# A decoder layer: the feed-forward as three passes of TensorE in one block, and weight work moved behind the first batch

**Profile.** The page is one execution under the profiler, slowest core; times in us unless marked ns, Lnnn a source line. Parts: engine busy times, 40 slices in busy tenths (PEclk is TensorE's granted clock), DMA queues, the critical chain, the costliest instruction groups (busy, mean ns, idle before and its releaser), DMA issues. The chain is left out here.

```text
span 2966.7 us, 56245 instructions
## 1 busy us (share of the span) xinstructions
PE 2578.2 (87%) x19502; PEld 1807.9 (61%) x19502; DVE 2185.5 (74%) x3794; ACT 1148.7 (39%) x1744; POOL 620.6 (21%) x1266
## 2 busy tenths in 40 slices
PE   2899999999999999999999968999998766665999
PEld 2677777777777777777777754444443322224888
DVE  5666777767777767767667747877777999997665
ACT  2333333333333333333333322222222888884333
POOL 3333333333333333333333310000000000000000
PEclk9999999999999999999999979999999999997999
DMA  3001111000111001110001003333332777777997
GB/s 79 24 31 31 34 34 34 30 31 31 34 34 34 26 31 34 34 34 30 30 31 34 31 27 130 141 140 124 133 141 103 243 256 260 258 258 275 331 337 259
DMA packets 142219, 311.08 MB, mean 105 GB/s; under 512 B 19243, under 2 KB 59755, under 8 KB 142187
## 3 DMA queue, kind: packets, MB, share of 16 engines
q1 hardware_dynamic: 119147, 243.55, 24.8%
q10 hardware_dynamic: 23040, 67.12, 5.6%
HBM read 159.62 MB, written 150.99 MB: 105 GB/s over the span
## 5 line engine op out<-in xcount | busy, mean ns | idle before, releaser
L1150 PE MATMUL ps<-R,wh 128*128 (+1 forms) x1536 | 458.3, 380 | 14.7 <-DVE R L1078 14.7
L1399 PE MATMUL ps<-R,wh 128*128 (+1 forms) x768 | 245.8, 382 | 124.0 <-ACT du L1382 115.6
L1150 PE MATMUL ps<-R,wl 128*128 (+1 forms) x768 | 291.8, 380 | 0.0
L1150 PEld LDWEIGHTS ps<-R,wh 128*128 128x128 f16 x1536 | 150.6, 98 | 197.2 <-DVE R L1078 15.1
L956 PEld LDWEIGHTS ps<-V,expT 128*128 128x128 f32 x2048 | 252.2, 193 | 0.4 <-ACT expT L690 0.4
L956 PE MATMUL ps<-V,expT 128*128 128x34 f32 x2048 | 252.2, 268 | 0.1
L1545 PE MATMUL ps<-wh,eh 128*128 128x256 f16 x768 | 210.5, 274 | 30.5 <-DVE el L1526 30.5
L1117 ACT ACTIVATE gs<-ps 128x1024 f32<-128x1024 f32 x96 | 98.3, 1024 | 339.6 <-PE ps L1150 339.6
L1399 PEld LDWEIGHTS ps<-R,wh 128*128 128x128 f16 x768 | 75.3, 98 | 249.7 <-ACT du L1382 108.9
L690 ACT ACTIVATE expT<-ps 128x512 f32<-128x512 f32 x320 | 176.9, 601 | 116.3 <-PE ps L806 90.1
L1545 PE MATMUL ps<-wl,eh 128*128 128x256 f16 x768 | 210.4, 274 | 0.0
(11 more groups left out here) (219 smaller groups left out, 6025.0 us busy)
## 6 DMA issues: line engine op xcount, KB each, us to landing
gate_scratch<-gs ACTq DMA_DIRECT2D x96, 512.0 KB, 3.8
df<-gate_scratch SPq DMA_DIRECT2D x96, 512.0 KB, 4.0
product_scratch<-dp SPq DMA_DIRECT2D x96, 512.0 KB, 2.9
ef<-product_scratch SPq DMA_DIRECT2D x96, 512.0 KB, 6.2
xin<-in_x SPq DMA_DIRECT2D x64, 256.0 KB, 2.6
x_scratch<-x SPq DMA_DIRECT2D x64, 256.0 KB, 2.0
xn_scratch<-xn3T SPq DMA_DIRECT2D x128, 128.0 KB, 1.7
xf<-xn_scratch SPq DMA_DIRECT2D x64, 256.0 KB, 4.0
```

Of the source, the lines that this page charges most:

```text
L1150: last = nc.tensor.matmul(o, lhs[:, w, col:col + P], r[:, part, :], start=(k == 0 and q == 0), stop=(k == KC - 1 and q == 2))
L1399: last = nc.tensor.matmul(o, lhs[:, 1, col:col + P], x3[:, part, :], start=(k == 0 and pas == 0), stop=(k == KC - 1 and pas == 2))
```

**Starting point.**

| what | value |
| --- | --- |
| time, median of 3 | 2969.74 us |
| the profiled execution's own time, and its span | 2968.43 us, 2966.7 us |
| busy over the span: TensorE, VectorE, ScalarE, GpSimd | 87%, 74%, 39%, 21% |
| first transposes of the first batch | 60.92 us |
| VectorE on the feed-forward weights before that (six costliest groups) | 28.8 us |
| gate and up block, first and last matmul | 1787.8 to 2286.6 us |
| gate level and product block, first matmul, and VectorE's last reduction | 2295.4 us, 2693.32 us |

**Task.**

```python
def act_qdq(x):
    qmax = 2.0 ** (ACT_BITS - 1) - 1.0
    scale = jnp.maximum(jnp.max(jnp.abs(x)) / qmax, 1e-12)
    return jnp.clip(jnp.round(x / scale), -qmax - 1.0, qmax) * scale
...
x = act_qdq(x)
up = act_qdq(x @ lpbq_dequant(w_up).T)
gate = act_qdq(x @ lpbq_dequant(w_gate).T)
sig = fixed_qdq_u16(jax.nn.sigmoid(gate))
gate = act_qdq(gate * sig)
o = act_qdq(gate * up)
return o @ lpbq_dequant(w_down).T
...
x = x + _L0_attn_ref(_layernorm(x, axis=-1), L0_attn_Wqkv, L0_attn_Wout, L0_attn_bout)
x = x + _L0_xattn_ref(_layernorm(x, axis=-1), ctx_768, mask_BxS2_bf1, L0_xattn_Wq, L0_xattn_Wk, L0_xattn_Wv, L0_xattn_Wo)
x = x + _L0_ffn_ref(_layernorm(x, axis=-1), L0_ffn_w_gate, L0_ffn_w_up, L0_ffn_w_down)
```

**Modification.** The two feed-forward blocks (and the one in between) become one block with three passes over the chunks. The first pass projects gate, stores it and takes its maxima. The second projects up only for its maximum, while gate is loaded, quantised and multiplied by its sigmoid level, and stored as 16-bit levels. The third projects up again and multiplies it by the loaded levels. GpSimd gets the sigmoid levels and the low part of the tokens. Maxima over partitions go through two TensorE transposes instead of GpSimd's reduction. In the first block the first batch's norm and the attention weights come first, and the feed-forward weights are prepared inside the first and the last batches.

```diff
+    z_d = nc.dram_tensor("level_scratch", (NCH * FT // 2, P, 2 * CH), I16).ap()
...
             dve.wait_ge(g_c, 2)
+            dve.wait_ge(ld_x[0], 16)
+            stats(0, 0, xin[0])
+            aggregate(0, 0)
...
+            normalise(0, 0, xin[0], xn1)
+            for half in range(2):
+                dve.wait_ge(a_wa, half + 1)
+                cut = slice(half * WA // 2, (half + 1) * WA // 2)
+                vec.scalar_tensor_tensor(out=wal[:, cut], in0=wa[:, cut], scalar=WUP, in1=wah[:, cut], op0=ALU.mult,
+                                         op1=ALU.subtract).then_inc(v_wa, 1)
...
+                late = 2 if only(b, 0) else 1 if only(b, 1) else 0 if only(b, NB - 2) else None
                 if s:
+                    if late is not None:
+                        spread_levels(late)
...
+                    if late is not None:
+                        round_levels(late)
...
+                    for w in range(3):
+                        scale_levels(w)
...
+        gs = [sb(f"gs{j}", [P, 2, CH], F32) for j in range(NP)]
+        gf = [sb(f"gf{j}", [P, G], F32) for j in range(NP)]
+        gq = [sb(f"gq{j}", [P, G], I16) for j in range(NP)]
+        sq = [sb(f"sq{j}", [P, G], U16) for j in range(NP)]
+        gz = [sb(f"gz{j}", [P, G], I16) for j in range(NP)]
+        uq = [sb(f"uq{j}", [P, G], I16) for j in range(NP)]
+        halves = [xf[i][:].rearrange("p k c -> p (k c)").bitcast(I16) for i in range(2)]
+        zl = [halves[0][:, 0:G], halves[0][:, G:2 * G], halves[1][:, 0:G]]
...
+            def load_gate(n, j):
+                sp.wait_ge(st_s[j], 16 * (n + 1))
+                sp.dma_start(gf[j][:], (g_d[n])[:, G * j:G * (j + 1)]).then_inc(ld_g[j], 16)
...
+            def store_level(n, j):
+                sp.wait_ge(v_z, n * NP + j + 1)
+                sp.dma_start(z_d[n * NP + j], gz[j][:]).then_inc(st_z[j], 16)
+            def up_chunk(n):
+                for j in range(NP):
+                    sp.wait_ge(g_q, (n - 1) * NP + j + 1)
+                    load_gate(n, j)
+                    store_level(n - 1, j)
+            with sp.Fori(1, NCH) as n:
+                up_chunk(n)
...
+            def low_part(n, par):
+                gp.wait_ge(a_hi, n - 1)
+                r = of_chunk(n).rearrange("p n k s c -> p (n k) s c")
+                nc.gpsimd.tensor_tensor(r[:, :, 1, :], xf[par][:], r[:, :, 0, :], ALU.subtract).then_inc(g_lo, 1)
...
+            def sigmoid_levels(n, j):
+                gp.wait_ge(a_s, n * NP + j + 1)
+                if not isinstance(n, int):
+                    gp.wait_ge(v_z, (n - 1) * NP + j + 1)
+                nc.gpsimd.tensor_tensor(ready[:, j:j + 1], tick[:], tick[:], ALU.add)
+                nc.gpsimd.tensor_scalar(sq[j][:], gf[j][:], 65536.0, 65535.0, ALU.mult, ALU.min).then_inc(g_q, 1)
...
+            with dve.Fori(0, NCH) as n:
+                for j in range(NP):
+                    dve.wait_ge(a_f, n * NP + j + 1)
+                    vec.tensor_reduce(at(gtop, n * NP + j), gs[j][:], AX.XY, ALU.max)
+                    vec.tensor_reduce(at(gmax, n * NP + j), gs[j][:], AX.XY, ALU.max, apply_absolute_value=True).then_inc(v_g, 1)
+            dve.wait_ge(v_g, NU)
+            def up_maximum(u, j):
+                dve.wait_ge(p_f, NU + u + 1)
+                vec.tensor_reduce(at(umax, u), pair(j), AX.XY, ALU.max, apply_absolute_value=True).then_inc(v_u, 1)
+            def gate_level(n, j):
+                dve.wait_ge(g_q, n * NP + j + 1)
+                if not (isinstance(n, int) and n < 1):
+                    dve.wait_ge(st_z[j], 16 * n)
+                vec.scalar_tensor_tensor(out=gz[j][:], in0=sq[j][:], scalar=sc[:, CS:CS + 1], in1=gq[j][:],
+                                         op0=ALU.mult, op1=ALU.mult).then_inc(v_z, 1)
...
+            with dve.Fori(3, NCH) as n:
+                for j in range(NP):
+                    up_maximum(n * NP + j, j)
+                    gate_level(n - 2, j)
...
+            def reduce_product(u, j):
+                dve.wait_ge(v_p, u + 1)
+                vec.tensor_reduce(at(pmax, u), gs[j][:], AX.XY, ALU.max, apply_absolute_value=True).then_inc(v_m, 1)
+            def product(n, j):
+                dve.wait_ge(a_f, NU + n * NP + j + 1)
+                dve.wait_ge(ld_z[j], 16 * (n + 1))
+                if not (isinstance(n, int) and n == 0):
+                    dve.wait_ge(st_s[j], 16 * (NCH + n))
+                    dve.wait_ge(v_m, (n - 1) * NP + j + 1)
+                vec.tensor_tensor(gs[j][:].rearrange("p a c -> p (a c)"), zl[j], uq[j][:], ALU.mult).then_inc(v_p, 1)
...
+            def gate_chunk(n, par, use, first):
+                evacuate(n, 0, first)
+                if use is not None:
+                    scale_x(n + 2, par, use)
+                evacuate(n, 1, first)
+                if use is not None:
+                    integers(n + 2, par)
+                evacuate(n, 2, first)
+                if use is not None:
+                    high_part(n + 2, par)
...
+            def gate_levels(n, j):
+                act.wait_ge(ld_g[j], 16 * (n + 1))
+                if not isinstance(n, int):
+                    act.wait_ge(v_z, (n - 1) * NP + j + 1)
+                nc.scalar.activation(gq[j][:], gf[j][:], ACT.Copy, scale=sc[:, KG:KG + 1]).then_inc(a_q, 1)
+                act.wait_ge(a_q, n * NP + j + 1)
+                nc.scalar.activation(gf[j][:], gq[j][:], ACT.Sigmoid, scale=sc[:, SG:SG + 1]).then_inc(a_s, 1)
...
+            def up_levels(n, j):
+                act.wait_ge(p_f, 2 * NU + n * NP + j + 1)
+                if not isinstance(n, int):
+                    act.wait_ge(v_p, (n - 1) * NP + j + 1)
+                nc.scalar.activation(uq[j][:].rearrange("p (a c) -> p a c", a=2), pair(j), ACT.Copy,
+                                     scale=sc[:, KU:KU + 1]).then_inc(a_f, 1)
...
+            def project(n, w, j):
                 for m in range(2):
                     o = pair(j)[:, m, :]
                     for k in range(KC):
                         col = k * FT * P + (2 * j + m) * P
+                        for q, (lhs, part) in enumerate(((wh, 0), (wl, 0), (wh, 1))):
+                            last = te.matmul(o, lhs[:, w, col:col + P], tokens(n, k, part),
+                                             start=(k == 0 and q == 0), stop=(k == KC - 1 and q == 2))
+                last.then_inc(p_f, 1)
...
+            def gate_chunk(n):
+                if isinstance(n, int):
+                    pe.wait_ge(v_r, n + 1)
+                else:
+                    pe.wait_ge(g_lo, n - 1)
+                for j in range(NP):
+                    if not (isinstance(n, int) and n < 1):
+                        pe.wait_ge(a_f, (n - 1) * NP + j + 1)
+                    project(n, 0, j)
...
+            def up_unit(n, j):
+                if isinstance(n, int) and n == 0:
+                    pe.wait_ge(a_f, NU - NP + j + 1)
+                else:
+                    pe.wait_ge(v_u, (n - 1) * NP + j + 1)
+                project(n, 1, j)
+            up_unit(0, 0)
+            across(3, 2, 2, pm[:, 0:2])
+            up_unit(0, 1)
...
+            def product_unit(n, j):
+                if isinstance(n, int) and n == 0:
+                    pe.wait_ge(v_u, NU - NP + j + 1)
+                else:
+                    pe.wait_ge(a_f, NU + (n - 1) * NP + j + 1)
+                project(n, 1, j)
...
-                for w, s in ((0, p_g), (1, p_u)):
-                    for j in range(NP):
...
-            def quantise_sigmoid(u, q):
-                dve.wait_ge(a_s, u + 1)
-                vec.tensor_scalar(sq[q % 2][:], gf[q % 3][:], 65536.0, 65535.0, ALU.mult, ALU.min).then_inc(v_q, 1)
```

More of the change, by code:

```diff
@@ L263, in nth, with only @@
             return h + (par + ahead) // 2 + 1
+        def only(b, n):
+            return isinstance(b, int) and b == n
         def there(b):
@@ L283, in load_ctx @@
                 sp.dma_start(ctxin[par][:, 0:C], ctx[b]).then_inc(ld_ctx[par], 16)
[L285 to L292, removed]
+            sp.wait_ge(v_0, 2)
+            load_ctx(0, 0)
+            sp.wait_ge(g_c, 1)
             for w2, w in ((wk2, wk), (wv2, wv)):
@@ L344, in _ @@
[L344 to L383, removed]
+            pool.memset(one[:], 1.0).then_inc(g_c, 1)
@@ L432, in _ @@
+            pool.tensor_copy(A2[:], HM[:, 0:2]).then_inc(g_c, 1)
+            for j in range(1, NPAIR):
+                gp.wait_ge(g_c, 6 + j)
+                pool.tensor_tensor(A2[:], A2[:], HM[:, 2 * j:2 * j + 2], ALU.add).then_inc(g_c, 1)
             gp.wait_ge(a_mk, 2)
             picks(0, 0)
-            gp.wait_ge(ld_w, 16 * 10)
+            av = AV1[:].rearrange("p (n a) -> p n a", a=2)
+            pool.affine_select(out=av[:, :, 0], in_=av[:, :, 0], compare_op=ALU.is_ge, fill=0.0, base=JA - 1,
+                               pattern=[[0, H // 2]], channel_multiplier=-1)
@@ new lines, in _ @@
```

(284 more changed lines are left out.)

542 lines of the change are left out of this document (205 added, 337 removed).

**Estimate beforehand.** TensorE was taken to bound passes 1 and 3, a gate-buffer loop pass 2, replacing VectorE's limit in the old second half. 2970 - 109 (feed-forward) - 20 (start) = 2841 us; predicted 2840, 8 times in 10 between 2795 and 2895.

**Effect.** New time over old: 1.0105, so slower.

The changed kernel takes 3001.77 us (median, 2998.07 to 3002.74) against 2969.55 us: a ratio of 1.0105, interval 1.0087 to 1.0122. It is 1.05% slower, where 2840 us was forecast. The profiled execution spans 2996.0 us; before it was 2966.7 us.

What follows compares the result with a forecast made beforehand.

Steps and rivals of the forecast that it cites:

- the feed-forward as three passes: Feed-forward up to the down projection: 250 + 278 + 250 + 20 = 798 us instead of 907, 109 us less.
- the cost of GpSimd's operation: Second pass, sigmoid levels: 1,024 columns take between about 1.2 and 2.5 us, from a two-input add of 512 columns, 1.27 us.
- The limit of the second pass: Gate buffer's load, two ScalarE reads and GpSimd's read: 7.9 to 9.2 us a chunk against TensorE's 7.8; 8.7 gives 278 us.
- 0.4 us for semaphores: Second pass: some 0.4 us for semaphores, counted in the gate buffer's loop of 7.9 to 9.2 us a chunk.
- The named way to end slower: Second pass: GpSimd and VectorE block each other, 5 us a gate unit, pass 480 us, kernel about 3040 us; slower 0.04.
- The first and the third pass: Feed-forward passes 1 and 3: TensorE bounds both, 2.6 us a unit against VectorE's 2.44; 250 us each.
- The start: First block: batch 0 begins near 22 us instead of 61; two thirds of some 29 us weight work lost; 20 us gained.

**Why the prediction was wrong.**

The forecast was 2840 us: 109 us less for the feed-forward as three passes, and 20 us less at the start. Measured were 3001.77 us, against 2969.55 before. The main cause is one operation. Moved to GpSimd, the making of the sigmoid levels (multiply, then minimum, 128x1024 fp32 in, 16-bit out) takes 4.48 us for a unit of 1,024 columns, and with the one-column operation ahead of it and the gaps 4.83 us; 96 units of that are 464 us of the second pass's 476. GpSimd was busy 97 of 100 us in it. With the levels made on VectorE again, and nothing else changed, the pass took 316 us and the kernel 2848.7 us, 4.1% faster than before the change.

- **The step that failed: the cost of GpSimd's operation, put at about 1.2 to 2.5 us for 1,024 columns.** It was scaled from a two-input fp32 addition of 512 columns (1.27 us), and a one-input operation of two steps was taken to be no dearer. The runs give three parts: 2.76 us with one arithmetic step, 0.86 us for the second step, and 0.87 us for a collision with VectorE. The first part alone is above the bound. The output's type was none of it: with fp32 out the operation took 4.475 us. The Trainium skill, "GPSIMD Engine Reference", section 4.1, calls one-input operations on GpSimd "roughly line-rate". This trace disagrees, with 3.62 us undisturbed, against 0.69 us for the same work on VectorE.
- **The limit of the second pass, put at a loop over a gate buffer of 7.9 to 9.2 us a chunk, with 8.7 taken: the wrong limit.** Load, two readings by ScalarE and one by GpSimd do form a loop, but with 4.83 us of GpSimd for each of three units a chunk takes 14.5 us by GpSimd alone. Had GpSimd's operation been as cheap as assumed, the loop could have mattered; no run shows that. The loop's 0.4 us for semaphores came from no row, and no run measured it.
- **The named way to end slower, that GpSimd and VectorE hold each other up, at 5 us a unit and 480 us for the pass (slower had a chance of 0.04): its size came true** (4.83 us, 476 us), **but largely by luck.** Its mechanism is a part only, and in one direction: VectorE's operation was hardly longer (1.30 us against 1.28). With one of VectorE's inputs taken from PSUM the collision was gone (3.62 us in all 96 units), and the kernel still took 2924.98 us. The Trainium skill, "SBUF — State Buffer", section "Who interferes with whom", states that a VectorE instruction with two SBUF inputs contends with a GpSimd instruction that reads SBUF. The trace agrees, with 4.49 against 3.62 us.
- **The first and the third pass, put at 250 us each: right.** They took 257.8 and 252.4 us, with TensorE busy nearly all the time; VectorE's 2.4 us a unit kept up with TensorE's 2.6. (The 249 us of matmuls behind the 250 are half of the old block's 498; 1,152 matmuls of 214 ns are 247.)
- **The start, put at 20 us gained: right in kind, too small.** The first projection of batch 0 began at 22.95 us instead of 62.72, and the feed-forward's first matmul 36.8 us earlier than before (28 to 32 us earlier in four more runs, each with one edit to the second pass, which leave this part as it is). So of some 40 us at least 28 remained at the end of the attention, net of the weight work inside the batches; the prediction had counted two thirds of that work, 19 us, as lost.

In sum: the stretch from the feed-forward's first matmul to down was forecast to shrink by 109 us and grew by 65.7, an error of 175 us; the start gave 17 us more than forecast. That makes 158 of the 162 us between 2840 and 3002; most of the rest is that the profiled execution was 3.7 us shorter than the median.

TensorE's granted clock had a mean of 0.85 of full speed in the second pass, so it ran there partly at the lower of its levels, 1.2 GHz. That did not hold the pass, since TensorE waited there for the maxima of up. With the levels on VectorE the clock was 1.00 in the middle of that pass, and 1.00 too with one input from PSUM, where TensorE was busy only 70 of 100 us.

**What to carry to other kernels.**

Three passes that are equal on one engine are equal only if each operation that is moved has been priced on the engine that receives it; an engine that sat idle may be several times slower for the same instruction. Price it by steps and inputs, from a row of the same operation, or run that operation alone before building on it. Where GpSimd is released by the same event as an operation of VectorE with two SBUF inputs, a collision can come in nearly every unit, since the two keep in step: here in 93 of 96.

**What the runs showed of the hardware.**

A second arithmetic step of GpSimd's tensor-scalar cost 0.86 us on 1,024 columns (3.62 against 2.76 us), while its output type made no difference (4.484 and 4.475 us). Its two-input subtraction of 1,024 columns, with fp16 for one input and the output, took 2.13 us, less than its one-input operation with a single step, 2.76 us.

The collision falls on the operation that comes second, and what it costs depends on how far behind the first that one begins. GpSimd's two-step operation took 4.49 us when it began 0.31 us after VectorE's, and 4.55 us at 0.21 us after it; the one-step form took 3.82 instead of 2.76 us at 0.09 us after it. VectorE's operation, behind GpSimd's one-step form, took 2.11 us when both began together, 2.04 at 0.07 us behind, 1.83 at 0.28, 1.53 at 0.58, and its usual 1.28 at 0.94. Up to 0.58 us behind, the lag and the length add up to 2.11 us, so VectorE was held up only during about the first 0.84 us of GpSimd's 2.76 (2.11 less 1.27, an estimate from these rows).

In the changed kernel two of VectorE's operations began behind a two-step operation of GpSimd, 0.92 and 2.30 us behind, and neither side was longer (1.28 and 1.27, 3.62 us). By the rows of the one-step form that is too late for a collision, so nothing here shows that the two forms differ; no run has VectorE's operation begin sooner behind the two-step form.
